# Pairwise field products: loops of four tiles, six stores per tile from a larger ring, x loaded two tiles at a time

**Profile.** One profiled execution on the slowest core, in us unless ns is written; L12 is line 12 of the kernel. 1 busy time (PEld: TensorE's weight loads), 2 busy tenths in 40 slices (PEclk: granted clock), 3 DMA queues, 4 the chain that ended last, 5 costly groups with the idle time before them and its releaser, 6 DMA issues.

```text
span 693.7 us, 8626 instructions
## 1 busy us (share of the span) xinstructions
PE 600.6 (87%) x2784; PEld 248.3 (36%) x2784; DVE 593.0 (85%) x880; ACT 38.8 (6%) x65; POOL 0.7 (0%) x6
## 2 busy tenths in 40 slices
PE   6699897998979899797997979989797997979981
PEld 3243342433424243342433325233342433424320
DVE  3699797997979899797997979989798897979992
ACT  2010000100001010010100001010010100001000
POOL 0000000000000000000000000000000000000000
PEclk9989998999999999899999989999999899999997
DMA  8999999999999999999999999999999999999996
GB/s 366 405 428 425 429 426 415 425 422 426 413 426 426 423 427 394 428 403 396 432 396 428 398 417 417 391 426 409 426 422 392 417 387 427 426 416 424 413 421 267
DMA packets 28954, 285.36 MB, mean 411 GB/s; under 512 B 3216, under 2 KB 3216, under 8 KB 6160
## 3 DMA queue, kind: packets, MB, share of 16 engines
q1 hardware_dynamic: 28944, 285.23, 99.1%
HBM read 25.17 MB, written 260.05 MB: 411 GB/s over the span
## 4 chain that ended last, share of the span: by engine, by line
DMA 52%; DVE 18%; PE 14%; issue 13%; DVEq 1%; SPq 0%
DMA out<-staging 52%; DVE staging L249 16%; PE products L211 12%; PE turned L180 2%; DVE staging L251 2%; DMA x_sb<-x 1%; DVEq L236 0%; SPq L140 0%; DVEq L235 0%; DVEq L120 0%; DVEq L88 0%
## 5 line engine op out<-in xcount | busy, mean ns | idle before, releaser
L249 DVE TENSOR_TENSOR staging<-products,x_sb 128x768 f32<-128x768 f32 (+6 forms) x624 | 574.9, 970 | 88.6 <-DMA out<-staging 62.2
L211 PE MATMUL products<-w_sb,left 64*128 64x384 f32 (+5 forms) x2528 | 564.1, 554 | 73.3 <-DVE staging L249 62.0
L211 PEld LDWEIGHTS products<-w_sb,left 64*128 64x128 f32 x2528 | 218.7, 193 | 385.4 <-DVE staging L249 254.3
L158 ACT COPY left<-turned 128x512 f32<-128x512 f32 x64 | 37.5, 586 | 598.7 <-PE turned L180 598.7
L251 DVE TENSOR_TENSOR staging<-products,x_sb 128x64 f32<-128x64 f32 x256 | 53.7, 215 | 0.0
L180 PE MATMUL turned<-ident,x_sb 128*128 128x128 f32 x256 | 45.0, 305 | 5.8 <-DMA x_sb<-x 5.8
L180 PEld LDWEIGHTS turned<-ident,x_sb 128*128 128x128 f32 x256 | 29.6, 151 | 45.9 <-issue 45.6
L158 ACT ACT_TABLE_LOAD x1 | 1.3, 1283 | 0.8 <-PEq L280 0.8
L151 POOL TENSOR_SCALAR_AFFINE_SELECT ident<-ident 128x128 f32<-128x128 f32 x1 | 0.3, 294 | 0.1
L149 POOL MEMSET ident<- 128x128 f32 x1 | 0.2, 205 | 0.3 <-POOLq L280 0.3
L280 POOL MEMSET const-bfloat16-1.0<- 128x1 bf16 x1 | 0.1, 102 | 0.0
## 6 DMA issues: line engine op xcount, KB each, us to landing
out<-staging SPq DMA_DIRECT2D x16, 1952.0 KB, 14.6
out<-staging SPq DMA_DIRECT2D x16, 1824.0 KB, 14.9
out<-staging SPq DMA_DIRECT2D x16, 1728.0 KB, 12.2
out<-staging SPq DMA_DIRECT2D x16, 1696.0 KB, 15.2
out<-staging SPq DMA_DIRECT2D x16, 1568.0 KB, 15.5
out<-staging SPq DMA_DIRECT2D x16, 1440.0 KB, 12.4
out<-staging SPq DMA_DIRECT2D x16, 1312.0 KB, 12.3
out<-staging SPq DMA_DIRECT2D x16, 1216.0 KB, 12.3
```

The costliest lines, as they stand in the source:

```text
L158: nc.scalar.copy(left[buf][:, b * BATCH:(b + 1) * BATCH, :].rearrange("p m b -> p (m b)"), turned[b % 2][:, :]).then_inc(left_set, 1)
L211: done = nc.tensor.matmul(products[slot][:, half, at * E:(at + size) * E], left[buf][rows, m, :], w_sb[rows, col:col + size * E], start=Tr ...
L249: done = nc.vector.tensor_tensor(dst, products[slot][:, :, at * E:(at + n) * E], right, ALU.mult)
```

**Timings so far.**

- median of 3 runs: 694.01 us
- the profiled execution: 695.41 us, span 693.7 us
- granted TensorE clock, mean: 0.944 of full speed
- TensorE busy: 600.6 us (87%)
- VectorE busy: 593.0 us (85%)
- ScalarE busy: 38.8 us (6%)
- DMA moved: 285.36 MB, mean 411 GB/s
- chain that ended last: DMA 52%, VectorE 18%, TensorE 14%, issue 13%

**Task.**

```python
PAIRS = np.array(list(itertools.combinations(range(32), 2)))   # 496 pairs (i, j), i < j
def reference(r_x, L0_rec_W):          # r_x: 2048 x 32 x 64, W: 496 x 64 x 64, float32
    xi = r_x[:, PAIRS[:, 0]]
    xj = r_x[:, PAIRS[:, 1]]
    return jnp.einsum('bpe,pfe->bpf', xi, W) * xj      # 2048 x 496 x 64, float32
```

**Change tried.** The loop body now holds four tiles and covers all 16 tiles, with none in front or behind; the counters `drained` and `stored` begin with credits, so that the first tile needs no case of its own. x has four buffers, filled two tiles per load; the first load is SyncE's, ahead of the weights, the later ones are issued by ScalarE. The ring has 343 pairs, and each tile is stored in six transfers in place of eleven, at places that alternate between even and odd tiles.

```diff
-LOOP = PAIRS // 2
-START = 28
+XBUFS = 4
...
-STORES = [[0], [1], [2], [3], [4], [5], [6], [7], [8, 9], [10, 11], [12, 13, 14, 15]]
+STORES = [[0], [1, 2], [3, 4], [5, 6], [7, 8, 9], [10, 11, 12, 13, 14, 15]]
...
-PLACE_FREE = {0: [(5, False), (6, False)], 1: [(7, False)], 2: [(8, False)], 3: [(9, False)],
-              4: [(10, False), (0, True)], 6: [(1, True)], 7: [(2, True)], 8: [(3, True)], 10: [(4, True)]}
+RING = 343
+PLACE = [[0, 61, 171, 265, 0, 87], [153, 214, 0, 94, 172, 259]]
+PLACE_FREE = [{0: [(2, False)], 1: [(3, False)], 2: [(4, False), (5, False)], 4: [(0, True), (1, True)]},
+              {0: [(2, False)], 1: [(3, False)], 2: [(4, False), (5, False)], 3: [(0, True)], 4: [(1, True)]}]
+CREDITS = [c for waits in PLACE_FREE[0].values() for c, same in waits if not same]
...
-        x_sb = [sb(f"x_sb{k}", [P, N * E]) for k in range(2)]
+        x_sb = sb("x_sb", [P, XBUFS, N * E])
-        staging = sb("staging", [P, LOOP * E])
+        staging = sb("staging", [P, RING * E])
...
-        def each_tile(eng, tile):
-            tile(0, 0, 0, True, False)
-            with eng.Fori(0, TILES // 2 - 1) as i:
-                tile(2 * i + 1, i, 1, False, False)
-                tile(2 * i + 2, i + 1, 0, False, False)
-            tile(TILES - 1, TILES // 2 - 1, 1, False, True)
+        def each_tile(eng, tile, to=None):
+            with eng.Fori(0, ROUNDS if to is None else to) as i:
+                for k in range(XBUFS):
+                    tile(XBUFS * i + k, i, k)
...
-            sp.dma_start(x_sb[0][:, :], x_rows[0:P, :]).then_inc(x_in[0], 16)
+            sp.dma_start(x_sb[:, 0:2, :], x_rows[0:2 * P, :].rearrange("(c b) n -> b c n", b=P)).then_inc(x_in[0], 16)
...
-                if not last:
-                    sp.dma_start(x_sb[1 - buf][:, :], x_rows[bass.ds((t + 1) * P, P), :]).then_inc(x_in[1 - buf], 16)
                 for c, couples in enumerate(STORES):
                     a, b = first_pair(2 * couples[0]), first_pair(2 * couples[-1] + 2)
-                    sp.wait_ge(drained, t * NSTEP + STORE_END[c] + 1)
-                    at = place(a)
+                    at = PLACE[buf % 2][c]
+                    sp.wait_ge(drained, SLOTS + t * NSTEP + STORE_END[c] + 1)
                     sp.dma_start(out_rows[bass.ds(t * P, P), a * E:b * E],
-                                 staging[:, at * E:(at + b - a) * E]).then_inc(stored[c], 16)
+                                 staging[:, at * E:(at + b - a) * E]).then_inc(stored[buf % 2][c], 16)
...
+            def tile(t, turn, buf, more=True):        # ScalarE
+                if buf % 2 == 0 and more:
+                    act.wait_ge(drained, SLOTS + t * NSTEP)
+                    at = (buf + 2) % XBUFS
+                    nc.scalar.dma_start(x_sb[:, at:at + 2, :],
+                                        x_rows[bass.ds((t + 2) * P, 2 * P), :].rearrange("(c b) n -> b c n", b=P)
+                                        ).then_inc(x_in[at // 2], 16)
+                for b in range(BATCHES):
+                    copy_left(t + 1, 1 - buf % 2, b)
```

More of the change, by code:

```diff
@@ L58, with place @@
 assert NSTEP % SLOTS == 0 and all(sum(p[2] + p[3] for p in s) <= BANK for s in STEPS)
-STORES = [[0], [1], [2], [3], [4], [5], [6], [7], [8, 9], [10, 11], [12, 13, 14, 15]]
+STORES = [[0], [1, 2], [3, 4], [5, 6], [7, 8, 9], [10, 11, 12, 13, 14, 15]]
 STORE_OF = {m: c for c, couples in enumerate(STORES) for m in couples}
 STORE_END = [max(k for k, s in enumerate(STEPS) for p in s if p[0] in couples) for couples in STORES]
-PLACE_FREE = {0: [(5, False), (6, False)], 1: [(7, False)], 2: [(8, False)], 3: [(9, False)],
-              4: [(10, False), (0, True)], 6: [(1, True)], 7: [(2, True)], 8: [(3, True)], 10: [(4, True)]}
+RING = 343
[3 more added lines that the diff above has]
+CREDITS = [c for waits in PLACE_FREE[0].values() for c, same in waits if not same]
 FLIPS = {21: 0, 25: 1, 29: 2, 33: 3}
-def place(pair):
-    return (pair + START) % LOOP
-assert place(first_pair(8)) == 0 and place(first_pair(24)) == 0
+def place(odd, i):
+    c = STORE_OF[i // 2]
+    return PLACE[odd][c] + first_pair(i) - first_pair(2 * STORES[c][0])
 def fields_kernel(nc, x, w, out):
     TILES = x.shape[0] // P
-    assert TILES % 2 == 0 and TILES >= 4
+    ROUNDS = TILES // XBUFS
+    assert TILES % XBUFS == 0 and ROUNDS >= 2
     x_rows = x.rearrange("b n e -> b (n e)")
@@ L105, in fields_kernel @@
         w_in = [sem(f"w_in{c}") for c in range(len(W_CHUNKS))]
-        x_in = [sem(f"x_in{k}") for k in range(2)]
+        x_in = [sem(f"x_in{k}") for k in range(XBUFS // 2)]
         ones_set = sem("ones_set")
@@ L112, in fields_kernel, with wait_x @@
         drained = sem("drained")
-        stored = [sem(f"stored{c}") for c in range(len(STORES))]
+        stored = [[sem(f"stored{odd}_{c}") for c in range(len(STORES))] for odd in range(2)]
         block = ctx.enter_context(nc.Block())
-        def each_tile(eng, tile):
-            tile(0, 0, 0, True, False)
-            with eng.Fori(0, TILES // 2 - 1) as i:
-                tile(2 * i + 1, i, 1, False, False)
-                tile(2 * i + 2, i + 1, 0, False, False)
-            tile(TILES - 1, TILES // 2 - 1, 1, False, True)
+        def each_tile(eng, tile, to=None):
+            with eng.Fori(0, ROUNDS if to is None else to) as i:
+                for k in range(XBUFS):
+                    tile(XBUFS * i + k, i, k)
+        def wait_x(eng, turn, buf):
+            eng.wait_ge(x_in[buf // 2], 16 * (turn + 1))
         @block.sync
         def _(sp):
-            sp.dma_start(x_sb[0][:, :], x_rows[0:P, :]).then_inc(x_in[0], 16)
+            sp.dma_start(x_sb[:, 0:2, :], x_rows[0:2 * P, :].rearrange("(c b) n -> b c n", b=P)).then_inc(x_in[0], 16)
             for c, couples in enumerate(W_CHUNKS):
@@ L130, in _, with tile @@
                 sp.dma_start(w_sb[:, a:b], w[a * P:b * P].rearrange("(p n) -> p n", p=P)).then_inc(w_in[c], 16)
-            def tile(t, turn, buf, first, last):
-                if not last:
-                    sp.dma_start(x_sb[1 - buf][:, :], x_rows[bass.ds((t + 1) * P, P), :]).then_inc(x_in[1 - buf], 16)
+            def tile(t, turn, buf):
                 for c, couples in enumerate(STORES):
                     a, b = first_pair(2 * couples[0]), first_pair(2 * couples[-1] + 2)
-                    sp.wait_ge(drained, t * NSTEP + STORE_END[c] + 1)
-                    at = place(a)
+                    at = PLACE[buf % 2][c]
+                    sp.wait_ge(drained, SLOTS + t * NSTEP + STORE_END[c] + 1)
                     sp.dma_start(out_rows[bass.ds(t * P, P), a * E:b * E],
-                                 staging[:, at * E:(at + b - a) * E]).then_inc(stored[c], 16)
+                                 staging[:, at * E:(at + b - a) * E]).then_inc(stored[buf % 2][c], 16)
             each_tile(sp, tile)
-            for c in range(len(STORES)):
-                sp.wait_ge(stored[c], 16 * TILES)
+            for odd in range(2):
+                for c in range(len(STORES)):
+                    sp.wait_ge(stored[odd][c], 16 * (TILES // 2 + (odd and c in CREDITS)))
         @block.gpsimd
@@ L155, in _, with copy_left @@
         def _(act):
-            def copy_left(t, buf, b):
+            def copy_left(t, odd, b):
                 act.wait_ge(flipped, t * BATCHES + b + 1)
-                nc.scalar.copy(left[buf][:, b * BATCH:(b + 1) * BATCH, :].rearrange("p m b -> p (m b)"),
+                nc.scalar.copy(left[odd][:, b * BATCH:(b + 1) * BATCH, :].rearrange("p m b -> p (m b)"),
                                turned[b % 2][:, :]).then_inc(left_set, 1)
@@ L162, in _, with flip @@
                 copy_left(0, 0, b)
[L164 to L170, removed]
+            def tile(t, turn, buf, more=True):
[7 more added lines that the diff above has]
+                    copy_left(t + 1, 1 - buf % 2, b)
+            each_tile(act, tile, ROUNDS - 1)
+            for k in range(XBUFS):
+                if k == XBUFS - 1:
+                    act.sem_inc(x_in[0], 16)
+                tile(TILES - XBUFS + k, ROUNDS - 1, k, k == 0)
         @block.tensor
         def _(pe):
-            def flip(t, buf, b, later=True):
-                if b >= 2 or later:
-                    pe.wait_ge(left_set, t * BATCHES + b - 1)
+            def flip(buf, b):
                 for c in range(BATCH):
@@ L180, in flip @@
                     done = nc.tensor.transpose(turned[b % 2][:, c * P:(c + 1) * P],
-                                               x_sb[buf][:, 2 * m * E:(2 * m + 2) * E], ident[:])
+                                               x_sb[:, buf, 2 * m * E:(2 * m + 2) * E], ident[:])
                 done.then_inc(flipped, 1)
@@ L185, in _, with tile @@
             pe.wait_ge(x_in[0], 16)
[L186 to L191, removed]
+            for b in range(BATCHES):
+                if b >= 2:
+                    pe.wait_ge(left_set, b - 1)
+                flip(0, b)
+            def tile(t, turn, buf):
+                odd = buf % 2
```

(33 more changed lines are left out.)

**Forecast.** The prediction took the transfers to bound the kernel: 694 us, less 5 for fewer packets, plus 1 for the later weights, gives 690 us, 8 in 10 between 682 and 697.

**Outcome.** New time over old: 0.9919, so faster.

The changed kernel takes 687.59 us (687.32 to 687.73) against 694.01 us before: a ratio of 0.9919 (of the means of five executions each), 95% interval 0.9897 to 0.9941. It is faster by 0.8%, which is 5.6 us by the means and 6.4 us by the medians. The profiled execution's span fell from 693.7 to 686.0 us.

The account below looks back on a forecast made before the run.

Parts of the forecast that it names:

- The transfers bound the kernel: Whole kernel: queue q1 keeps its sixteen engines busy for 99.1% of the span, moving 285.23 MB; the change moves the same bytes.
- VectorE running further ahead: Staging ring: the larger ring lets VectorE run further ahead, but off the path, so no gain was counted.
- Fewer packets give back 5 us: Stores: 80 fewer stores remove 10,240 of 28,954 packets; with some 40% of packets gone, about 5 us come back.
- the difference between 434 and 426 GB/s: All transfers: 657 us at the best rate, 670 at the ordinary; most of those 13 us ascribed to packet and transfer starts and ends.
- The slow stretches stay: Windows at 366 to 389 GB/s: blamed on x loads or the memory itself, expected to remain unchanged.
- The engines have work without a gap: Transfer engines: already supplied without a gap; the larger last store is issued behind a backlog, so transfers end with the bytes.
- The rival that I named: Tile boundaries and last store: late-freed places idle engines, half a microsecond per tile, 702 us; slower by over 0.5% given 0.16.
- The double x load at the start costs 1 us: Kernel start: weights come one x tile later, 1.05 MB or about 2.5 us, engines staying busy; counted as 1 us.

**Why the prediction was right, and where a step of it failed.**

The forecast was 690 us with a range of 682 to 697; the kernel takes 687.59 us, against 694.01 us before. In what follows the transfer engines' time is the sum of all packets' durations over 16. It splits into bytes (about 0.0367 ns for each), a fixed 9.1 ns for each packet, and slowness beyond these; idle time is the span less this sum.

**The transfers bound the kernel: right.** The engines' time was 688.1 of 693.7 us before and 676.1 of 686.0 us after, and the changes to the transfers alone moved the kernel's time (the two runs told below). A ring of 343 pairs against one of 248, both with eleven stores, x on the stores' queue and no loop, measured 690.06 and 689.85 us: VectorE running further ahead was worth nothing there.

**Fewer packets give back 5 us: right in kind, near in size, and the size is in part luck.** I got it from the difference between 434 and 426 GB/s, but the 5 us stretch with 434 GB/s has a DMA share of 1.02, so its excess over 426 can be packets counted across its edge. The packet records give the term directly, 9.1 ns for each packet beyond its bytes, and it fell from 16.5 to 9.9 us with 40% fewer packets. Only half of that is seen in the time: with the eleven stores put back alone, the changed kernel took 690.95 us, 3.4 us more, since the finer stores also left 2.6 us less of idle time. The Trainium skill, page "DMA: Bandwidth & Descriptors", section "Why small descriptors are slow (HBM only)", gives a fixed overhead of about 3 cycles per packet. The trace shows such a fixed cost also at 5 to 28 KB per packet, where it is 9 ns, more than those cycles would be at the 850 MHz that the page has for the fabric (an estimate from it, 3.5 ns).

**The slow stretches stay: wrong, and this is the step that failed.** I ascribed the stretches with 366 and 389 GB/s to the loads of x or the memory, and then left them alone, although the change moves the loads to another queue and halves their number. Slowness beyond size fell from 16.5 to 10.9 us, and it goes with how x is loaded. With the later loads of x issued by ScalarE in the kernel before, and nothing else changed, the time fell from 692.77 to 689.97 us, and the x packets on the new queue, q10, took 309.7 ns on average, where all x packets had averaged 389 ns. With x put back on the stores' queue in the changed kernel, it took 693.92 us, 6.3 us more and as long as the kernel before (ratio 1.0021), with 40% fewer packets. So the queue of x is worth 2.8 us by itself and 6.3 us in the changed kernel, against 3.4 us for the coarser stores. Loading x in pairs helps on the stores' queue too: there x packets averaged 356 to 359 ns in place of 389. The Trainium skill, page "DMA: Bandwidth & Descriptors", section "Queues, rings and completion order", says that an engine round-robins between the queues it has work for. The trace agrees: on q10 each of the last six loads of x, 256 packets, ran over 14.2 to 16.5 us, and 235 to 283 packets of the stores began between its own. With x on the stores' queue the same six loads ran over 8.1 to 10.3 us, with 55 to 124 store packets begun between theirs. Why reads are slower behind or in front of writes on one queue, no run here shows.

**The engines have work without a gap: wrong.** Their idle time rose from 5.6 to 9.8 us. The rival that I named, coarse stores that come free late, is a part of it: with x on ScalarE's queue and the stores in eleven parts idle time was 7.2 us. What I had not priced at all is the loop. VectorE stood still for 5.37, 5.80 and 6.59 us at the three jumps back of the four-tile loop, and behind the second and the third of these pauses, some 19 us after it began, the transfer engines ran short of work by 1.4 and 1.1 us. With all tiles written out the time was 683.39 us, 4.2 us less, and idle time 6.5 us. The two parts, 2.6 and 3.3 us, come to more than the 4.2 us of new idle time: they work together, and with eleven stores the engines are not short of work behind the pauses. The loop of two tiles before had 0.8 us of waits for nothing named in all. The Trainium skill, page "Runtime: NRT & Kernel Launch", section "Instruction fetch mechanics", says that an engine holds two blocks of 256 instructions, fetched in sequence, and that a jump to one outside them waits for a fetch. This agrees with the trace. VectorE's loop body grew from some 200 to some 390 instructions, and the packets on the instruction queue q14 from 4 to 20. Before, q14 moved nothing from 112 us, in the first pass of the two-tile loop, to 681 us, behind its last. With the four-tile loop, in each of the three pauses a packet of 8,192 B began on q14, at 183.6, 349.4 and 516.5 us, 2.1 to 2.2 us before VectorE went on; the six pauses in the kernels with eleven stores and with x on the stores' queue show the same. That VectorE waited for this packet is inferred from these times, since the profile names no releaser.

**The double x load at the start costs 1 us: not seen.** VectorE began its first products later (a wait of 14.3 against 11.7 us), but the transfer engines were as busy as before in the meantime, so nothing of it reached the end.

The main cause of the measured gain (6.4 us by the medians, 7.7 us in the two traces) is less time in the transfer engines for the same bytes, 12.0 us in all (688.1 to 676.1). About half of it (6.6 us) comes from 40% fewer packets and half (5.6 us) from x loads that slow down less beside the stores, 3.6 us of that by their own queue. 4.2 us of new idle time, from the four-tile loop and the coarse stores together, take a third of it back. The forecast came near with the right bound, but also by luck: it left out the 5.6 us of slowness and the 4.2 us of idle time, which nearly cancel.

**What to carry to other kernels.**

When the transfer engines are busy all the time, split their busy time before pricing a change: bytes, a fixed cost for each packet, and packets slower than their size explains. The last part shows which transfers disturb each other, and a second queue for the loads may remove it. A larger ring brought nothing here; buffers that let a load be twice as large made its packets faster (389 to 359 ns). A longer loop body is not free: look at what each engine does at the jump back, by its place in time and not by the label "issue" alone, and count a pause of an engine in front of the bottleneck by how much work the bottleneck still has queued.

**What the runs showed of the hardware.**

- A packet of a store costs about 0.0367 ns per byte and about 9 ns, from 5 to 28 KB alike; a semaphore packet 9 ns.
- Packets of a load of x took 389 ns on average on the queue of the stores when loaded one tile at a time, 356 to 359 ns in pairs, and 310 to 320 ns on a queue of their own, for the same 8,192 B.
- Two queues share the engines packet by packet: 256 packets of x and 235 to 283 of the stores in the same 14 to 16 us.
- A jump back to the head of a loop body of some 390 VectorE instructions cost VectorE 4.9 to 6.6 us, in nine of nine cases with an 8,192-byte packet on the instruction queue 2.1 to 2.2 us before it went on; with a body of some 200 the pause at a tile boundary was 0.6 us at most, and no such packet ran after the loop's first pass.
